# Self attention of a decoder kernel: the causal mask for the maxima, added by VectorE in place of TensorE

## The chip, the cores and the metric

One Trainium2 chip, one core. The metric is the device time of one execution in microseconds (us). TensorE does the matmuls, VectorE (DVE) and ScalarE (ACT) read PSUM, where TensorE writes, and SBUF; GpSimd (POOL) works in SBUF; SyncE (SP) issues the DMAs. Each engine runs its own list of instructions in order, and the engines wait for each other by semaphores.

## What is computed

A decoder of two layers over 32 rows of the batch, 100 tokens of 256 values each, 16 heads of 16 values. Each layer is a causal self attention, an attention to a context of 1444 keys and a feed-forward, each followed by a residual addition and a layer norm. The change touches the two causal self attentions alone. Cut to what matters:

```python
# layer 0: X is normed first; layer 1: x as it is
Q, K, V = split_heads(Xn @ Wq + bq), split_heads(Xn @ Wk + bk), split_heads(Xn @ Wv + bv)
scores = einsum('bhqd,bhkd->bhqk', Q, K) / sqrt(16)
causal = tril(ones((100, 100), dtype=bool))
A = softmax(where(causal, scores, -inf), axis=-1)
AV = einsum('bhqk,bhkd->bhqd', A, V)
x = layernorm(x + (merge_heads(AV) @ Wo + bo))
```

## The kernel before, in words

`self_attention_pass` runs twice, as attn0 (at some 25 to 310 us of the execution) and attn1 (some 1480 to 1780 us). A pass goes over the 32 rows of the batch; four rows stand written out in a loop body (BODY = 4), the first and last four outside the loop. The sixteen heads of a row make two units, s = 0 and s = 1, of eight heads each. In a unit the heads lie in the tile `score_ps` as four PSUM banks (slots, i) with two heads of 100 columns each (e): 100 queries by 800 columns. All of a pass's scores go through these same four banks.

A unit's softmax takes two computations of the scores. First the scores for the maxima, with the queries on the partitions: `scores_for_max` (L622) waits for the previous use of the banks (probs_ready), writes the mask with four bf16 matmuls (L628: the identity times `causal`, which holds 0 or -1e30), and adds the eight products of queries and keys into the same places (`scores`, L611, the matmuls L616; in f32 each is two instructions). On VectorE `take_max` (L772) reduces the 800 columns to eight maxima a query (L776, which gives max_taken) and writes their negatives into `neg_max` (L782, which gives neg_ready). TensorE turns them (`turn_neg`, L647), VectorE adds them to the queries (`less_max`, L790, which gives less_ready), and `scores_for_probs` (L633) computes the scores again with keys on the partitions, the maximum already taken off, into the same banks. It waits for less_ready, and for max_taken of the unit after it, whose scores for the maxima stood in the banks just before. ScalarE takes the exponential (L529), GpSimd sets to zero what lies ahead of the diagonal (L449), and TensorE applies the result to the values (`apply`, L662).

The order of the work is written by hand in `step` of each engine. TensorE, for row b: scores for the maxima (b, 1); apply (b-1, 1); project_out (b-2) (L693); scores for the probabilities (b, 0); turn_neg (b, 1); a projection of later rows (L608 with the transposes L583, or L593); scores for the maxima (b+1, 0); apply (b, 0); turn_out (b-1) (L675); scores for the probabilities (b, 1); turn_neg (b+1, 0); another projection (L593 or L608); turn_mixed (b-1) (L682). VectorE, for row b: take_max (b, 1); residual_moments (b-2) (L808 the residual addition, L811 to L814 the moments); less_max (b, 1); the norm's moments of row b+4, in attn0 alone (L757 to L760); take_max (b+1, 0); normalize (b-1) (L798, L799); scale_rows (b-2) (L818); less_max (b+1, 0); norm_rows (b+4) (L769, in attn1 the copy L766).

The tile `turn_ps` is shared: turn_neg writes it, less_max reads it, project_out writes it, and the residual addition L808 reads it. So turn_neg (b, 1) waits for summed_done of row b-2 too.

Of the kernel before, what the change touches and what calls it, by code (L numbers as in the profile page):

```python
# [8 lines left out]
ALU = mybir.AluOpType  # L9
# [56 lines left out]
def after(engine, sem, count):  # L66

    if not isinstance(count, int) or count > 0:
        engine.wait_ge(sem, count)
# [201 lines left out]
def self_attention_pass(nc, prefix, x_tokens, constants, weights, following):  # L271
# [22 lines left out]
    with ExitStack() as stack:  # L294
# [9 lines left out]
        k_kept = [mem.sbuf(f"k_kept{p}", [128, KD, 2, PAIR, SEQ]) for p in range(2)]  # L304
        q_less = [mem.sbuf(f"q_less{s}", [128, 2, SEQ]) for s in range(KD)]
        row_max = mem.sbuf("row_max", [SEQ, 2, SLOTS])
        neg_max = [mem.sbuf(f"neg_max{s}", [SEQ, 2 * 128]) for s in range(KD)]
# [30 lines left out]
        v_done, v_copied, v_ready = mem.sem("v_done"), mem.sem("v_copied"), mem.sem("v_ready")  # L338
        max_scores, max_taken, neg_ready = mem.sem("max_scores"), mem.sem("max_taken"), mem.sem("neg_ready")
        neg_turned, less_ready = mem.sem("neg_turned"), mem.sem("less_ready")  # L340
        prob_scores, probs_ready, applied = mem.sem("prob_scores"), mem.sem("probs_ready"), mem.sem("applied")
# [32 lines left out]
        with nc.Block() as block:  # L374
# [199 lines left out]
            def _(pe):  # L574
# [36 lines left out]

                def scores(left, right, masked):

                    for e in range(2):
                        for i in range(SLOTS):
                            last = nc.tensor.matmul(score_ps[0:SEQ, i, e * SEQ:(e + 1) * SEQ],  # L616
                                                    left(e)[OUT_ROWS * i:OUT_ROWS * (i + 1), :],
                                                    right(e)[OUT_ROWS * i:OUT_ROWS * (i + 1), :], start=not masked,
                                                    stop=(not masked or e == 1))
                    return last  # L620

                def scores_for_max(b, s, r, j):  # L622

                    parity = (r // PAIR) % 2
                    pe.wait_ge(qk_ready, KD * pair_of(j, r) + s + 1)
                    after(pe, probs_ready, KD * (b - 1) + s + 1 if not number(b) or b >= 1 else 0)
                    for i in range(SLOTS):
                        nc.tensor.matmul(score_ps[0:SEQ, i, 0:2 * SEQ], ident_bf[0:SEQ, 0:SEQ],  # L628
                                         causal[:, :, :].rearrange("p e s -> p (e s)"), start=True, stop=False)
                    scores(lambda e: q_kept[parity][:, s, e, r % PAIR, :],  # L630
                           lambda e: k_all[parity][:, s, r % PAIR, :], True).then_inc(max_scores, 1)

                def scores_for_probs(b, s, r):  # L633
# [3 lines left out]
                    scores(lambda e: k_kept[parity][:, s, e, r % PAIR, :],  # L637
                           lambda e: q_less[s][:, e, :], False).then_inc(prob_scores, 1)

# [107 lines left out]
            def _(dve):  # L747
# [24 lines left out]
                def take_max(b, s):  # L772

                    dve.wait_ge(max_scores, KD * b + s + 1)
                    after(dve, neg_ready, KD * b + s)
                    nc.vector.tensor_reduce(row_max[:, :, :].rearrange("q e i -> q i e"),  # L776
                                            score_ps[0:SEQ, :, 0:2 * SEQ].rearrange("q i (e k) -> q i e k", e=2),
                                            AX.X, ALU.max).then_inc(max_taken, 1)
                    dve.wait_ge(max_taken, KD * b + s + 1)
                    after(dve, neg_turned, KD * (b - 1) + s + 1 if not number(b) or b >= 1 else 0)  # L780
# [2182 lines left out]
```

## Time and profile before

| | us |
|---|---|
| median of 3 runs | 3202.64 (3200.53 to 3202.68) |
| the profiled execution, its time | 3197.57 |
| its span | 3195.9 |
| TensorE, matmuls busy | 2985.9 (93%) |
| VectorE busy | 2279.4 (71%) |
| ScalarE busy | 1708.8 (53%) |
| GpSimd busy | 1440.4 (45%) |

The page gives the busy time of each engine over the span, and the same in 40 slices. A matmul's end is modelled, so what counts of TensorE is the distance between starts. The groups of instructions by line give the duration of one; the timeline gives starts in us from the span's start, and in square brackets how long the engine sat idle and who is taken to have released it ("issue": nothing that the profile shows). The windows give busy time and the granted clock of TensorE (1.00 is 2.4 GHz, 0.50 is 1.2 GHz) in a stretch.

### The profile page before, as it was taken

The page shows a single profiled execution, that of the slowest core. Times are in us where ns is not written, and L with a number is a line of the kernel's source. Part 1 is how long each engine was busy: PE and PEld are TensorE (multiplying, and loading weights), DVE is VectorE, ACT ScalarE, POOL GpSimd, SP SyncE. Part 2 cuts the span into 40 slices and gives each one's busy share as a digit, 9 for nine tenths or more (in the row PEclk, how much of TensorE's full clock was granted, in tenths as well). Part 3 has the DMA queues.
Part 4 walks back from the last instruction along what each step waited for, and adds up shares of the span by engine and source line. Part 5 has one row for each costly group of instructions (what it writes and reads, how often), then busy time and mean ns, then how long its engine had stood idle before and what let it go on. Part 6 is the DMA issues. An engine that isn't in the chain of part 4 may idle for free. (4 is left out here: it accounts for less than half of the span.)

```text
span 3195.9 us, 101882 instructions
## 1 busy us (share of the span) xinstructions
PE 2985.9 (93%) x36269; PEld 2080.8 (65%) x36288; DVE 2279.4 (71%) x3920; ACT 1708.8 (53%) x3314; POOL 1440.4 (45%) x2287
## 2 busy tenths in 40 slices
PE   7999899999989999996999799999999999999898
PEld 5777555555645656565777577777777777776455
DVE  4666699999955555553555688888888888886466
ACT  4555566666611111112555377777777777777443
POOL 3554578778720000002444344454445444443565
PEclk9999899999999999997999799999999999999899
DMA  5000388888850000006000177877777777875010
GB/s 132 1 0 1 97 212 224 219 221 217 219 169 14 14 12 2 9 10 143 3 0 1 43 166 174 179 180 173 175 180 178 173 174 179 180 174 121 32 52 31
DMA packets 207304, 358.20 MB, mean 112 GB/s; under 512 B 36472, under 2 KB 162600, under 8 KB 199500
## 3 DMA queue, kind: packets, MB, share of 16 engines
q1 hardware_dynamic: 205884, 355.48, 45.9%
q8 instruction: 71, 1.16, 0.2%
q10 hardware_dynamic: 1296, 1.12, 0.1%
q14 instruction: 53, 0.43, 0.0%
HBM read 264.72 MB, written 85.07 MB: 109 GB/s over the span
## 5 line engine op out<-in xcount | busy, mean ns | idle before, releaser
L2795 DVE TENSOR_REDUCE cross_part_max<-cross_max_ps 100x2 f32<-100x960 f32 (+1 forms) x768 | 867.6, 1157 | 157.9 <-PE cross_max_ps L2698 91.3
L2608 ACT ACTIVATE cross_probs<-cross_prob_ps 124x400 f32<-124x400 f32 x1536 | 735.8, 504 | 255.4 <-PE cross_prob_ps L2713 227.8
L2713 PE MATMUL cross_prob_ps<-cross_query_op,cross_key_op 99*128 99x100 bf16 x6144 | 545.8, 209 | 6.8 <-ACT cross_probs L2608 1.6
L2713 PEld LDWEIGHTS cross_prob_ps<-cross_query_op,cross_key_op 99*128 99x128 bf16 x6144 | 376.1, 97 | 219.6 <-ACT cross_probs L2608 105.3
L2694 PE MATMUL cross_max_ps<-cross_key_op,cross_query_op 96*100 96x480 bf16 (+1 forms) x1536 | 462.8, 373 | 2.1 <-DVE cross_part_max L2795 2.1
L2729 PE MATMUL cross_out_ps<-cross_probs,cross_values 120*32 120x100 f32 x12288 | 345.1, 252 | 19.8 <-ACT cross_out_t L2615 16.1
L1061 ACT ACTIVATE moe_tanh_g<-moe_gate_ps 128x512 f32<-128x512 f32 (+1 forms) x112 | 61.8, 552 | 464.2 <-PE moe_up_ps L1114 461.3
L2729 PEld LDWEIGHTS cross_out_ps<-cross_probs,cross_values 120*32 120x32 f32 x12288 | 260.6, 110 | 52.9 <-issue 23.0
L776 DVE TENSOR_REDUCE attn_row_max<-attn_score_ps 100x8 f32<-100x800 f32 x128 | 127.1, 993 | 200.5 <-PE attn_score_ps L616 198.6
L1048 POOL TENSOR_TENSOR moe_rstd<-moe_var_eps,shared_minus_half 128x4 f32<-128x4 f32 x7 | 7.1, 1011 | 536.1 <-DVE moe_var_eps L1266 536.1
L2466 POOL TENSOR_TENSOR cross_neg_parts<-cross_neg_max,cross_zeros 100x4 bf16<-100x4 f32 x128 | 26.9, 210 | 480.2 <-DVE cross_neg_max L2807 480.2
L1941 POOL TENSOR_TENSOR memory_parts<-memory_rest,memory_parts 128x1464 bf16<-128x1464 f32 x63 | 228.0, 3618 | 5.0
L1939 POOL TENSOR_TENSOR memory_parts<-memory_rest,memory_zeros 128x1464 bf16<-128x1464 f32 x63 | 166.6, 2644 | 119.4 <-DVE memory_rest L2179 119.4
L529 ACT ACTIVATE attn_probs_t<-attn_score_ps 100x800 f32<-100x800 f32 x128 | 107.2, 838 | 202.0 <-PE attn_score_ps L616 202.0
L423 POOL TENSOR_TENSOR attn_x_bias<-layer_x_tokens,attn_bias_o 100x4 f32<-100x4 f32 (+1 forms) x252 | 82.5, 328 | 283.0 <-ACT attn_probs_t L529 282.7
L2108 PE MATMUL memory_out_ps<-memory_keys,memory_probs_t 120*100 120x256 f32 (+1 forms) x768 | 205.9, 379 | 1.8 <-DVE memory_summed L2213 1.8
L2466 POOL TENSOR_TENSOR cross_values<-cross_keys,cross_zeros 120x704 f32<-120x704 f32 (+1 forms) x256 | 206.2, 827 | 0.0
L1237 DVE SCALAR_TENSOR_TENSOR moe_gated<-moe_tanh_g,moe_gate_ps 128x512 f32<-128x512 f32 (+1 forms) x112 | 70.6, 630 | 169.8 <-ACT moe_tanh_g L1061 164.6
L1978 ACT ACTIVATE memory_mask_bias<-memory_mask_row,memory_hidden_bias 1x1320 bf16<-1x1320 uint8 x31 | 186.0, 6001 | 0.4 <-POOL memory_mask_bias L1927 0.4
L2085 PE MATMUL memory_score_ps<-memory_keys_t,memory_x_t 128*100 128x480 f32 (+1 forms) x384 | 181.0, 594 | 0.0
L2694 PEld LDWEIGHTS cross_max_ps<-cross_key_op,cross_query_op 96*100 96x100 bf16 x1536 | 153.7, 127 | 35.5 <-issue 7.0
L2071 PE MATMUL memory_turn_ps<-shared_ident,memory_keys 120*128 120x120 f32 (+1 forms) x768 | 128.9, 293 | 42.5 <-DVE memory_keys_t L2163 42.4
(258 smaller groups left out, 6234.6 us busy)
## 6 DMA issues: line engine op xcount, KB each, us to landing
cross_key_op<-key_parts SPq DMA_DIRECT2D x384, 183.0 KB, 2.8
key_parts<-memory_parts SPq DMA_DIRECT2D x567, 122.0 KB
cross_key_op<-key_parts SPq DMA_DIRECT2D x384, 122.0 KB, 2.8
memory_keys<-in_ctx SPq DMA_DIRECT2D x32, 1320.0 KB
cross_keys<-in_ctx SPq DMA_DIRECT2D x32, 1320.0 KB
cross_key_op<-key_parts SPq DMA_DIRECT2D x384, 61.0 KB, 3.4
memory_keys<-in_ctx SPq DMA_DIRECT2D x32, 124.0 KB
cross_keys<-in_ctx SPq DMA_DIRECT2D x32, 124.0 KB
```

The lines of the kernel that those rows point to most:

```text
L1939: chain(nc.gpsimd.tensor_tensor(out=columns(parts[pp][:, 1, k, :, :]), in0=columns(rest[:, k, :, :]), in1=zeros[:, :].to_broadcast([128, w ...
L1941: nc.gpsimd.tensor_tensor(out=columns(parts[pp][:, 2, k, :, :]), in0=columns(rest[:, k, :, :]), in1=columns(parts[pp][:, 1, k, :, :]), op= ...
L1978: nc.scalar.activation(mask_bias[p % 2][:, 0:body].rearrange("o (t p) -> o p t", p=TILE), flags[:, 0:body].rearrange("o (p t) -> o p t", p ...
L2071: last = nc.tensor.transpose(bank[:, n * TILE:n * TILE + rows], every_second(keys[p][0:rows, t, :], k), ident[0:rows, 0:rows])
L2085: last = nc.tensor.matmul(score_ps[0:SEQ, c, 0:width], x_t[:, k, :], keys_t[p % 2][:, k, c, 0:width], start=False, stop=(k == KD - 1))
L2108: last = nc.tensor.matmul(out_ps[0:SEQ, 0:DIM], probs_t[0:rows, t, :], keys[p][0:rows, t, :], start=(t == 0), stop=(t == TILES - 1))
L2466: return nc.gpsimd.tensor_tensor(out=out, in0=in_, in1=nothing.to_broadcast(list(out.shape)), op=ALU.add)
L2608: nc.scalar.activation(probs[:, (CHUNKS * g + c) % 2, i, :], prob_ps[0:LAST, i % 2, 0:FOUR_Q], ACT.Exp, scale=SCALE).then_inc(probs_ready, 1)
L2694: last = nc.tensor.matmul(max_ps[0:SEQ, 2 * pair + i, 0:chunk_width(c)], query_op[0:STACK, h, :], key_op[g][0:STACK, c, 2 * pair + i, 0:ch ...
L2713: last = nc.tensor.matmul(target, key_op[g][:, c, i, n * TILE:n * TILE + FULL], query_op[:, FOUR * g + i, :], start=(t < TILES - 1), stop= ...
L2729: last = nc.tensor.matmul(out_ps[OUT_ROWS * i:OUT_ROWS * (i + 1), SEQ * g:SEQ * (g + 1)], values[0:rows, t, g, VALUE * i:VALUE * i + OUT_R ...
L2795: nc.vector.tensor_reduce(part_max[:, h:h + 2, c], max_ps[0:SEQ, 2 * pair:2 * pair + 2, 0:chunk_width(c)], AX.X, ALU.max).then_inc(max_tak ...
```

## The change

The four mask matmuls of a unit go. VectorE instead adds the mask to the scores in a tensor_tensor from PSUM to a new SBUF tile `seen` (100 queries by 4 slots by 200), with `causal` broadcast over the slots; the reduction reads `seen`. max_taken, which frees the PSUM banks, is now given by the addition; a new semaphore max_ready stands between the reduction and the negation. The scores matmuls are no longer accumulated on something.

```diff
--- before.py
+++ after.py
@@ -303,6 +303,7 @@
         k_all = [mem.sbuf(f"k_all{p}", [128, KD, PAIR, SEQ]) for p in range(2)]
         k_kept = [mem.sbuf(f"k_kept{p}", [128, KD, 2, PAIR, SEQ]) for p in range(2)]
         q_less = [mem.sbuf(f"q_less{s}", [128, 2, SEQ]) for s in range(KD)]
+        seen = mem.sbuf("seen", [SEQ, SLOTS, 2 * SEQ])
         row_max = mem.sbuf("row_max", [SEQ, 2, SLOTS])
         neg_max = [mem.sbuf(f"neg_max{s}", [SEQ, 2 * 128]) for s in range(KD)]
         v_raw = mem.sbuf("v_raw", [SEQ, DIM])
@@ -337,6 +338,7 @@
         qk_done, qk_ready = mem.sem("qk_done"), mem.sem("qk_ready")
         v_done, v_copied, v_ready = mem.sem("v_done"), mem.sem("v_copied"), mem.sem("v_ready")
         max_scores, max_taken, neg_ready = mem.sem("max_scores"), mem.sem("max_taken"), mem.sem("neg_ready")
+        max_ready = mem.sem("max_ready")
         neg_turned, less_ready = mem.sem("neg_turned"), mem.sem("less_ready")
         prob_scores, probs_ready, applied = mem.sem("prob_scores"), mem.sem("probs_ready"), mem.sem("applied")
         past_ready = mem.sem("past_ready")
@@ -609,14 +611,13 @@
                                                 start=(k == 0), stop=(k == KD - 1))
                     last.then_inc(v_done, 1)
 
-                def scores(left, right, masked):
+                def scores(left, right):
 
                     for e in range(2):
                         for i in range(SLOTS):
                             last = nc.tensor.matmul(score_ps[0:SEQ, i, e * SEQ:(e + 1) * SEQ],
                                                     left(e)[OUT_ROWS * i:OUT_ROWS * (i + 1), :],
-                                                    right(e)[OUT_ROWS * i:OUT_ROWS * (i + 1), :], start=not masked,
-                                                    stop=(not masked or e == 1))
+                                                    right(e)[OUT_ROWS * i:OUT_ROWS * (i + 1), :], start=True, stop=True)
                     return last
 
                 def scores_for_max(b, s, r, j):
@@ -624,18 +625,15 @@
                     parity = (r // PAIR) % 2
                     pe.wait_ge(qk_ready, KD * pair_of(j, r) + s + 1)
                     after(pe, probs_ready, KD * (b - 1) + s + 1 if not number(b) or b >= 1 else 0)
-                    for i in range(SLOTS):
-                        nc.tensor.matmul(score_ps[0:SEQ, i, 0:2 * SEQ], ident_bf[0:SEQ, 0:SEQ],
-                                         causal[:, :, :].rearrange("p e s -> p (e s)"), start=True, stop=False)
                     scores(lambda e: q_kept[parity][:, s, e, r % PAIR, :],
-                           lambda e: k_all[parity][:, s, r % PAIR, :], True).then_inc(max_scores, 1)
+                           lambda e: k_all[parity][:, s, r % PAIR, :]).then_inc(max_scores, 1)
 
                 def scores_for_probs(b, s, r):
                     parity = (r // PAIR) % 2
                     pe.wait_ge(less_ready, KD * b + s + 1)
                     pe.wait_ge(max_taken, UNITS if number(b) and b == LAST_ROW else KD * b + s + 2)
                     scores(lambda e: k_kept[parity][:, s, e, r % PAIR, :],
-                           lambda e: q_less[s][:, e, :], False).then_inc(prob_scores, 1)
+                           lambda e: q_less[s][:, e, :]).then_inc(prob_scores, 1)
 
                 def turn_neg(b, s):
 
@@ -773,10 +771,14 @@
 
                     dve.wait_ge(max_scores, KD * b + s + 1)
                     after(dve, neg_ready, KD * b + s)
+                    nc.vector.tensor_tensor(out=seen[:, :, :], in0=score_ps[0:SEQ, :, 0:2 * SEQ],
+                                            in1=causal[:, :, :].rearrange("p e s -> p (e s)").unsqueeze(1)
+                                            .to_broadcast([SEQ, SLOTS, 2 * SEQ]), op=ALU.add).then_inc(max_taken, 1)
+                    dve.wait_ge(max_taken, KD * b + s + 1)
                     nc.vector.tensor_reduce(row_max[:, :, :].rearrange("q e i -> q i e"),
-                                            score_ps[0:SEQ, :, 0:2 * SEQ].rearrange("q i (e k) -> q i e k", e=2),
-                                            AX.X, ALU.max).then_inc(max_taken, 1)
-                    dve.wait_ge(max_taken, KD * b + s + 1)
+                                            seen[:, :, :].rearrange("q i (e k) -> q i e k", e=2),
+                                            AX.X, ALU.max).then_inc(max_ready, 1)
+                    dve.wait_ge(max_ready, KD * b + s + 1)
                     after(dve, neg_turned, KD * (b - 1) + s + 1 if not number(b) or b >= 1 else 0)
                     spread = neg_max[s][:, HD:HD + 2 * (128 - HD)].rearrange("q (e w) -> q e w", e=2)
                     nc.vector.tensor_scalar(spread[:, :, 0:3 * OUT_ROWS + 1:OUT_ROWS], row_max[:, :, :], -1.0, None,
```

## Rows read from the trace of the kernel before

**Rows 1.** The page, part 1: busy time, share and instructions of each engine.
```profile
PE 2985.9 (93%) x36269; PEld 2080.8 (65%) x36288; DVE 2279.4 (71%) x3920; ACT 1708.8 (53%) x3314; POOL 1440.4 (45%) x2287
```

**Rows 2.** Windows: busy time by engine, TensorE's granted clock, DMA share, GB/s.
```profile
20.00:40.00 20.00, 14.60 (x140) 11.53 (x140) 5.60 (x13) 5.43 (x11) 2.26 (x4) 0.74 0.97 214
160.00:220.00 60.00, 58.23 (x882) 45.23 (x877) 40.96 (x117) 34.65 (x72) 30.39 (x59) 1.00 0.00 0
320.00:340.00 20.00, 12.92 (x45) 7.93 (x43) 6.29 (x16) 4.98 (x6) 9.44 (x14) 0.57 0.00 0
1510.00:1520.00 10.00, 8.17 (x123) 6.64 (x116) 6.25 (x12) 5.77 (x13) 7.51 (x9) 1.00 0.08 19
```

**Rows 3.** The tile of the scores: counts and durations (min/median/max, ns).
```profile
L628 PE MATMUL attn_score_ps<-shared_causal,shared_ident_bf x512: 247/249/374, 25.8 to 1766.3; 100*100 100x200 bf16 x171
L776 DVE TENSOR_REDUCE attn_row_max<-attn_score_ps x128: 992/993/995, 27.1 to 1767.1; 100x8 f32<-100x800 f32 x128
```

**Rows 4.** Timeline of attn0 around one row: start, duration (us), engine, line.
```profile
157.24 0.51 PE L628 MATMUL attn_score_ps<-shared_causal,shared_ident_bf 100*100 100x200 bf16 x4
...
157.67 0.61 PE L616 MATMUL attn_score_ps<-attn_k_all,attn_q_kept 32*100 32x100 f32 x16
...
158.35 0.99 DVE L776 TENSOR_REDUCE attn_row_max<-attn_score_ps 100x8 f32<-100x800 f32 x1 [1.23 <-PE attn_score_ps L616]
...
159.75 0.61 PE L616 MATMUL attn_score_ps<-attn_q_less,attn_k_kept 32*100 32x100 f32 x16
160.02 0.43 DVE L808 TENSOR_TENSOR attn_summed<-attn_turn_ps,attn_x_bias 100x256 f32<-100x256 f32 x1 [0.46 <-PE attn_turn_ps L693]
...
160.54 0.36 PE L647 MATMUL attn_turn_ps<-shared_ident,attn_neg_max 100*128 100x100 f32 x2 [0.18 <-issue]
...
161.96 0.51 PE L628 MATMUL attn_score_ps<-shared_causal,shared_ident_bf 100*100 100x200 bf16 x4
...
162.31 0.15 DVE L760 TENSOR_SCALAR attn_var_eps<-attn_mean_var 100x1 f32<-100x1 f32 x1
...
162.39 0.61 PE L616 MATMUL attn_score_ps<-attn_k_all,attn_q_kept 32*100 32x100 f32 x16
...
163.07 0.99 DVE L776 TENSOR_REDUCE attn_row_max<-attn_score_ps 100x8 f32<-100x800 f32 x1 [0.61 <-PE attn_score_ps L616]
...
164.10 0.18 DVE L782 TENSOR_SCALAR attn_neg_max<-attn_row_max 100x8 f32<-100x8 f32 x1
...
164.12 0.61 PE L616 MATMUL attn_score_ps<-attn_q_less,attn_k_kept 32*100 32x100 f32 x16
164.18 0.26 DVE L798 RECIPROCAL attn_inv_sum<-attn_wide_ps 100x16 f32<-100x16 f32 x1
...
164.66 0.39 PE L647 MATMUL attn_turn_ps<-shared_ident,attn_neg_max 100*128 100x100 f32 x2
...
166.44 0.51 PE L628 MATMUL attn_score_ps<-shared_causal,shared_ident_bf 100*100 100x200 bf16 x4
```

**Rows 5.** Timeline, TensorE alone, cut so that single matmuls can be told apart.
```profile
159.01 0.59 PE L693 MATMUL attn_turn_ps<-attn_wo,attn_mixed_t 128*100 128x256 f32 x2
...
159.22 0.59 PE L693 MATMUL attn_turn_ps<-attn_wo,attn_mixed_t 128*100 128x256 f32 x2
```

**Rows 6.** Groups of VectorE by line and shape: busy us, mean ns, idle before.
```profile
L2195 DVE TENSOR_REDUCE memory_part_max<-memory_score_ps 100x1 f32<-100x484 f32 x32 | 20.9, 652 | 0.0
...
L1621 DVE TENSOR_TENSOR qffn_total<-qffn_total,qffn_x_res 128x512 f32<-128x512 f32 x12 | 14.0, 1164 | 0.4
...
L1597 DVE TENSOR_TENSOR qffn_x_rest<-qffn_xt_ps,qffn_x_parts 128x1024 f32<-128x1024 f32 x6 | 7.3, 1218 | 1.8 <-ACT qffn_x_parts L1486 1.8
...
L1204 DVE TENSOR_REDUCE moe_rank<-moe_greater 128x32 f32<-128x256 f32 x6 | 2.5, 420 | 0.2
```

**Rows 7.** Timeline of attn1: the scores for the maxima and the turning after.
```profile
1613.69 0.61 PE L616 MATMUL attn_score_ps<-attn_k_all,attn_q_kept 32*100 32x100 f32 x16
...
1616.67 0.36 PE L647 MATMUL attn_turn_ps<-shared_ident,attn_neg_max 100*128 100x100 f32 x2 [0.30 <-issue]
```

## The prediction

> **What bounds the kernel now.** I read the page first, for where TensorE is the busy engine [rows 1]; then the windows of the two self attention passes, since the change touches nothing else; then the timeline of one row of the batch, which carries the whole argument. In the passes TensorE is busy 58.2 of 60 us at full clock, VectorE 41.0, ScalarE 34.7, GpSimd 30.4 [rows 2]. So TensorE's queue sets the pace, one batch row in 166.44 - 157.24 = 9.20 us (the rows of the other parity, which have a shorter projection at their end, are somewhat faster), and there are 32 rows in each of two passes. A row has two units (eight heads each): 128 reductions for the maxima and 512 mask matmuls in all, four to a unit [rows 3].
>
> The timeline shows more than a busy engine [rows 4]. In each unit TensorE leaves the maxima's scores (L616) for other work and comes back twice to something that VectorE must have done: to the scores for the probabilities, which overwrite the same banks and wait for max_taken, and to the turning of the negated maxima (L647), which waits for neg_ready. In the second unit printed the reduction ends at 163.07 + 0.99 = 164.06 and the scores start at 164.12: that wait is a tie already. L647 follows those scores with no wait for VectorE. In the first unit L647 waits for something else, the residual add L808 (160.02 + 0.43 = 160.45, L647 at 160.54), because both use turn_ps, and L808 stands behind take_max in VectorE's order. So VectorE's chain is hidden by very little.
>
> **What is removed.** Four bf16 mask matmuls ahead of the scores of each unit. From the first of them to the first L616 is 157.67 - 157.24 = 0.43 us. Not all of it goes. L616 works in tiles of 32 rows, and the change from full-array matmuls to such tiles costs something by itself: two L693 matmuls stand 0.21 apart, and from the third of the four to the next L616 are 159.75 - 159.22 = 0.53, which is 2 x 0.21 and 0.11 of change [rows 4, 5]. That 0.11 is in the 0.43 too, and stays, since what stands ahead of L616 then (turn_mixed, turn_x, project) is full-array as well. I take 0.43 - 0.11 = 0.32 us for a unit. Bounds: 0.43 if the change of tiling costs nothing behind a short transpose, 0.28 if it costs some 0.15. The Trainium skill, TensorEngine Tiling (Array Packing), section Key Properties, says that changing the tiling mode drains the engine; by it the 0.11 stays, and counting 0.43 instead would make the sum below 14 us smaller.
>
> **What is added.** One tensor_tensor of 100x800 per unit, PSUM and bf16 in, SBUF out. Nearest row: L1597, which reads f32 from PSUM and bf16 from SBUF, 1024 elements in 1218 ns; the smaller PSUM rows (L2195: 484 in 652 ns) lie on the same line, (1218 - 652) / 540 = 1.05 ns an element [rows 6]. So 800 take 1218 - 224 x 1.04 = 0.985 us. The reduction now reads SBUF. It took 993 ns from PSUM [rows 3]; from SBUF the one row of the same operation is L1204, 256 elements in 420 ns, and 420 + 544 x 1.04 = 986 ns. I take 0.985 for both. Bounds: 0.89 for the reduction, and 10% more for each. The Trainium skill, VectorE: DVE Perf Modes, section The TRN2 errata, gives VectorE a fixed cost of 58 cycles with an SBUF source against 120 with PSUM at 0.96 GHz; by that an estimate for the reduction is 0.89 us and the sum below would be 12 us smaller; L1204 speaks against it, as its fixed part, 420 - 267 = 153 ns, is that of the PSUM rows.
>
> **What is moved.** max_taken is now given by the add, which ends as long after the scores as the reduction did (0.985 against 0.99). So the scores for the probabilities are not held up, nor ScalarE's exponentials and GpSimd's masks behind them. But neg_max, and L808 behind it, come one reduction and one semaphore step later (from reduction to L782 is 164.10 - 164.06 = 0.04). Behind L647 in TensorE's order stand the projections, the next unit's scores, everything; so each delay there stops the engine.
>
> **The sum, by the distance between two points of TensorE's order** [rows 4].
> First unit of a row, from L616 for the maxima to L647. Before: 160.54 - 157.67 = 2.87. After: VectorE starts 158.35 - 157.67 = 0.68 after L616; add 0.985, step 0.04, reduction 0.985, step 0.04, then L808 starts 0.08 after L782's start (independent neighbours overlap: 164.10 to 164.18), so at 2.81, takes 0.43, and 0.09 to L647. That is 3.33: +0.46.
> Second unit: before 164.66 - 162.39 = 2.27. After: 0.68 + 0.985 + 0.04 + 0.985 + 0.04 + 0.17 (L782) + 0.08 = 2.98: +0.71.
> From L647 to the next L616 for the maxima, twice a row: -0.32 each.
> A row: 0.46 + 0.71 - 0.64 = +0.53 us. TensorE would then stand idle about 0.7 us in each unit, some 85% busy.
>
> What hides the rest, and whether it still does: after L808 VectorE runs to the end of L760 (162.31 + 0.15), 2.44 after L808's start; in the new row this is 2.81 + 2.44 = 5.25 after L616, and the next add is due 3.33 + 1.42 + 0.11 + 0.68 = 5.54 after it. So 0.29 us of cover remains; if it went, each 0.1 beyond it would cost 0.1 a row, 3 us in the first pass (the second has no norm at that place). VectorE's load rises from 41.0/60 x 9.0 = 6.15 us a row by 2 x 0.985 to 8.1 of some 9.5, 85%, and is not itself the bound. The removed PSUM writes and the new tile seen cost nothing else; no DMA is touched.
>
> Over the kernel: 64 rows x 0.46 = 29.4; in the second pass every other row had L647 later already (1616.67 - 1613.69 = 2.98, not 2.87 [rows 7]), so less 16 x 0.11 = 1.8; rows 0 and 1 of a pass have no L808 to wait for, less 0.4; 64 x 0.71 = 45.4; less 128 x 0.32 = 41.0. Together +31.6. At a pass's opening the clock is partly the lower one (0.74 on average from 20 to 40 us [rows 2]): there TensorE's own work hides the chain and the removed matmuls save double, so I take off 2. Result +30 us: 3197.6 + 30 = 3227.6 against the profiled execution. Its time lies 5 us under the median of the runs; on the median, 3202.6 + 30 = 3232.6.
>
> **The rivals.**
> (a) TensorE's saving survives whole, as VectorE has a third of its time idle: 128 x 0.32 = 41 less, 3162. It decides where the chain is shorter than TensorE's work between the same points, 2.27 us in the second unit; the chain is 2.98, and only a reduction of under 0.27 us would do. Chance 0.03.
> (b) Out of SBUF the reduction runs at two elements a step: 0.15 + 0.42 = 0.57. Then both distances shrink by 0.415: 2.92 (+0.05) and 2.57 (+0.30), less 0.64, -0.29 a row: -19 us, 3184. L1204, from SBUF at the full step, speaks against it. Chance 0.04.
> (c) Both small terms fall well: 0.43 saved and a reduction of 0.89. A row +0.53 - 0.22 - 0.19 = +0.12, +8 us, 3210; a little more of the same is no change. Chance 0.08.
> (d) VectorE suffers beside GpSimd in SBUF. L1621 (two SBUF inputs, 512 elements) took 1164 ns, where L1597's line gives 1218 - 512 x 1.04 = 685 [rows 6]. The add and the reduction have one SBUF input each, like L808, which keeps its 0.43 here. With 10% on both, 0.2 x 128 = 25 us more: 3258. Chance 0.10.
> (e) With 85% of activity the granted clock falls: a row's 8 us of TensorE's work would double, hundreds of us. A stretch at 82% had 1.00, one at 65% had 0.57 [rows 2]. Chance 0.03.
> The forecast, +15 to +45 us, has the remaining 0.72. The range takes in most of (c) and (d): 3212 to 3258. What a measurement can tell from no change is about 0.2%, 6.4 us: faster 0.07 (a, b), same 0.07 (the lower part of c), slower 0.86.
>
> **What would show it.** Right: L647 waits on VectorE (neg_max in the second unit, summed in the first) in nearly every unit, 0.6 to 0.8 us each; L616 for the maxima to L647 is 3.3 and 3.0 us; the add and the reduction near 0.985; L616 for the probabilities follows the add by 0.06; L616 stands 0.3 closer to what preceded the masks; the row takes about 9.7 us. Wrong: L647 without waits (a); a reduction near 0.57 (b); L616 directly behind the transposes (c); durations over 1.05 (d); a clock under 1.00 in mid-pass (e); or a new wait of the add for VectorE's own queue, if the 0.29 of cover is less than I think.

## The result, and the profile after

The changed kernel takes 3239.62 us (median of four runs, 3235.96 to 3243.73), against 3201.59 us for the kernel before in the same runs (3195.06 to 3202.68). The ratio is 1.0119, with a 95% interval of 1.0106 to 1.0132: slower by 38 us. The profiled execution took 3238.81 us, with a span of 3237.0 us against 3195.9 before, so the traces differ by 41.1 us.

The page, part 1, of the kernel after (the line that answers to [rows 1]):

```profile
PE 2951.3 (91%) x35776; PEld 2038.0 (63%) x35776; DVE 2425.4 (75%) x4048; ACT 1708.9 (53%) x3314; POOL 1452.7 (45%) x2287
```

TensorE has 34.6 us less to do (2985.9 - 2951.3) and the kernel is 41 us longer. VectorE has 146 us more.

Windows of the kernel after, the same stretch as in [rows 2]: busy time of TensorE, its weight loads, VectorE, ScalarE and GpSimd, then the granted clock, the DMA share and GB/s:

```profile
160.00:220.00 60.00, 50.38 (x768) 37.94 (x762) 51.81 (x122) 32.59 (x69) 29.60 (x56) 1.00 0.00 0
```

TensorE fell from 58.23 to 50.38 busy us of 60, VectorE rose from 40.96 to 51.81. The granted clock stayed at 1.00 (the 2.4 GHz level) at 84% busy. Neither engine is full now. That is the sign of a chain that goes to and fro between them.

The tile of the masked scores in the kernel after (answers to [rows 3]; min/median/max in ns):

```profile
L774 DVE TENSOR_TENSOR attn_seen<-attn_score_ps,shared_causal x128: 975/992/993, 26.5 to 1809.4; 100x800 f32<-100x800 f32 x128
L778 DVE TENSOR_REDUCE attn_row_max<-attn_seen x128: 987/987/991, 27.6 to 1810.4; 100x8 f32<-100x800 f32 x128
```

Two passes over the same 800 elements, each as long as the one before. Now the waits of attn0, from 60 to 290 us (who waits for whom: us in all, times, longest):

```profile
PEld attn_turn_ps L645 <- DVE attn_neg_max L784: 41.2, 47, 1.2
PE attn_turn_ps L645 <- DVE attn_neg_max L784: 34.0, 47, 1.0
```

Before, the turning (L647 there, L645 now) had no wait of this kind. Now TensorE stands still ahead of it in 47 of 47 units of the stretch, 34.0 / 47 = 0.72 us each.

The timeline of attn0 after, over the same stretch of time as [rows 4] and somewhat further. The kernel is behind by then, so its units stand one row earlier in the pass; the unit of 162.39 in [rows 4] is here the last one, whose add starts at 172.71. Lines moved: the scores L616 are L618, the turning L647 is L645, the reduction L776 is the add L774 and the reduction L778, L782 is L784, L808 is L810:

```profile
157.68 0.61 PE L618 MATMUL attn_score_ps<-attn_k_all,attn_q_kept 32*100 32x100 f32 x16
...
158.36 0.99 DVE L774 TENSOR_TENSOR attn_seen<-attn_score_ps,shared_causal 100x800 f32<-100x800 f32 x1 [0.76 <-PE attn_score_ps L618]
...
159.39 0.99 DVE L778 TENSOR_REDUCE attn_row_max<-attn_seen 100x8 f32<-100x800 f32 x1
...
159.74 0.61 PE L618 MATMUL attn_score_ps<-attn_q_less,attn_k_kept 32*100 32x100 f32 x16
160.41 0.18 DVE L784 TENSOR_SCALAR attn_neg_max<-attn_row_max 100x8 f32<-100x8 f32 x1
...
160.58 0.42 DVE L810 TENSOR_TENSOR attn_summed<-attn_turn_ps,attn_x_bias 100x256 f32<-100x256 f32 x1
...
161.11 0.36 PE L645 MATMUL attn_turn_ps<-shared_ident,attn_neg_max 100*128 100x100 f32 x2 [0.76 <-DVE attn_neg_max L784]
...
162.78 0.61 PE L618 MATMUL attn_score_ps<-attn_k_all,attn_q_kept 32*100 32x100 f32 x16
...
163.46 0.99 DVE L774 TENSOR_TENSOR attn_seen<-attn_score_ps,shared_causal 100x800 f32<-100x800 f32 x1 [0.45 <-PE attn_score_ps L618]
...
164.49 0.99 DVE L778 TENSOR_REDUCE attn_row_max<-attn_seen 100x8 f32<-100x800 f32 x1
...
164.51 0.61 PE L618 MATMUL attn_score_ps<-attn_q_less,attn_k_kept 32*100 32x100 f32 x16
...
165.51 0.18 DVE L784 TENSOR_SCALAR attn_neg_max<-attn_row_max 100x8 f32<-100x8 f32 x1
165.59 0.25 DVE L800 RECIPROCAL attn_inv_sum<-attn_wide_ps 100x16 f32<-100x16 f32 x1
...
165.74 0.39 PE L645 MATMUL attn_turn_ps<-shared_ident,attn_neg_max 100*128 100x100 f32 x2 [0.62 <-DVE attn_neg_max L784]
...
167.10 0.61 PE L618 MATMUL attn_score_ps<-attn_k_all,attn_q_kept 32*100 32x100 f32 x16
...
172.71 0.99 DVE L774 TENSOR_TENSOR attn_seen<-attn_score_ps,shared_causal 100x800 f32<-100x800 f32 x1 [0.28 <-PE attn_score_ps L618]
```

The reader can repeat the forecast's two distances. First unit, 161.11 - 157.68 = 3.43 us (before 2.87). Second unit, 165.74 - 162.78 = 2.96 (before 2.27). The scores for the probabilities are not later: 159.74 - 157.68 = 2.06 and 164.51 - 162.78 = 1.73, as before. TensorE's stretches from the turning to the next scores are shorter: 167.10 - 165.74 = 1.36, where the unit at the same place of the loop had 1.70 before (table below; in [rows 4] the two stretches are of other places). The profile names only L784 as what ended the wait of the first unit, but L784 had ended at 160.59. The turning started at 161.11, 0.11 after the end of the residual add L810 (161.00).

Taken over both passes, from the starts of TensorE's instructions alone (medians of units 16 to 55 of each pass, counted from 0; four rows are eight units):

```
                           before             after
scores to turning, 2nd     2.27               2.96
scores to turning, 1st     2.85 to 2.90       3.42 to 3.43, one in four 3.67
turning to next scores     1.70/1.85/2.22/2.02  1.36/1.50/1.87/1.67
eight units, attn0/attn1   36.12 / 36.21      38.59 / 38.60
first to last scores       283.84 / 287.38    303.63 / 307.93
```

The four values of a stretch belong to four units in a row, the one after a second unit first. The two passes are 19.8 and 20.6 us longer, 40.3 of the 41.1 us. In attn1 every fourth first unit before had 2.97, the others 2.85 to 2.89.

### The profile page after: what moved, and what is told of

Same layout as the page of the kernel before. It is cut to its first block and busy times, and to the rows that moved or that the text cites. A ratio compares the mean times of both kernels' runs of the same rounds, so it can differ in the third digit from the quotient of the medians.

```text
span 3237.0 us, 101005 instructions
## 1 busy us (share of the span) xinstructions
PE 2951.3 (91%) x35776; PEld 2038.0 (63%) x35776; DVE 2425.4 (75%) x4048; ACT 1708.9 (53%) x3314; POOL 1452.7 (45%) x2287
## 5 line engine op out<-in xcount | busy, mean ns | idle before, releaser
L774 DVE TENSOR_TENSOR attn_seen<-attn_score_ps,shared_causal 100x800 f32<-100x800 f32 x128 | 126.9, 991 | 115.1 <-PE attn_score_ps L618 115.1
L1116 PE MATMUL moe_gate_ps<-moe_x_t,moe_wg 128*128 128x512 f32 (+1 forms) x392 | 166.8, 548 | 1.4 <-DVE moe_hidden_t L1241 1.4
```

Of the source, the lines that this page charges most:

```text
L1116: last = nc.tensor.matmul(ps[:, u % 2, 0:tokens(g)], w[e][:, k, f * 128:(f + 1) * 128], x_t[p][:, k, 0:tokens(g)], start=(k == 0), stop=(k ...
```

## The experiments

The theory: each unit is a chain from the scores over VectorE to the turning, the added pass lengthens it by about a microsecond less what was spare, TensorE waits there because everything stands behind the turning in its queue, and the removed matmuls give back a third of a microsecond per unit at another place. The first rival: the price is in what the added pass does to VectorE and its neighbours as a whole (VectorE's load, SBUF shared with GpSimd), not in that wait.

### Both masks at once

The changed kernel with the four matmuls put back as well. The mask is then added twice to the scores from which the maxima are taken.

```
+                    for i in range(SLOTS):
+                        nc.tensor.matmul(score_ps[0:SEQ, i, 0:2 * SEQ], ident_bf[0:SEQ, 0:SEQ],
+                                         causal[:, :, :].rearrange("p e s -> p (e s)"), start=True, stop=False)
                     scores(lambda e: q_kept[parity][:, s, e, r % PAIR, :],
-                           lambda e: k_all[parity][:, s, r % PAIR, :]).then_inc(max_scores, 1)
+                           lambda e: k_all[parity][:, s, r % PAIR, :], True).then_inc(max_scores, 1)
```

> The changed kernel with the four mask matmuls put back ahead of the scores (the mask is then added twice, so the maxima are those of doubly masked scores, which are the same). My theory: TensorE stands still in each unit until VectorE's add, reduction and negation are through, a chain that starts only behind the scores, so the masks lie ahead of the chain and nothing hides them: the distances from the scores to the turning stay at 3.43 and 2.96 us, the distance from the turning to the next scores grows by 0.34, and the kernel takes 128 x 0.345 = 44 us more than the changed one, some 3283 us (+82 on the kernel before). Rival: TensorE's idle 0.6 to 0.8 us in each unit soaks the masks up, as idle time elsewhere in the trace does; then it stays within 5 us of the changed kernel, 3240.

Measured: 3283.92 us, ratio to before 1.0264 [1.0247, 1.0282]. TensorE and the scores' tile in the timeline of attn0 (here the turning is L649 and the masks are L630):

```profile
172.81 0.61 PE L618 MATMUL attn_score_ps<-attn_k_all,attn_q_kept 32*100 32x100 f32 x16
173.49 0.99 DVE L778 TENSOR_TENSOR attn_seen<-attn_score_ps,shared_causal 100x800 f32<-100x800 f32 x1 [0.79 <-PE attn_score_ps L618]
...
175.77 0.39 PE L649 MATMUL attn_turn_ps<-shared_ident,attn_neg_max 100*128 100x100 f32 x2 [0.62 <-DVE attn_neg_max L788]
...
177.03 0.51 PE L630 MATMUL attn_score_ps<-shared_causal,shared_ident_bf 100*100 100x200 bf16 x4
...
177.47 0.61 PE L618 MATMUL attn_score_ps<-attn_k_all,attn_q_kept 32*100 32x100 f32 x16
```

From scores to turning 175.77 - 172.81 = 2.96, as in the changed kernel. From turning to the next scores 177.47 - 175.77 = 1.70 against 1.36 there. So the masks on TensorE cost 0.34 us a unit even when TensorE has waits elsewhere: 3283.92 - 3239.62 = 44.3 us, over 128 units 0.346 each. The saving is on the path in full, and lies outside the chain. The distance between the first mask and the first L618 is 0.44 here; some 0.09 of it stays when the masks go.

### No mask at all

The kernel before without the four matmuls and with nothing in their place: the mask is left out of the maxima, which are then taken over all 100 keys.

```
-                    for i in range(SLOTS):
-                        nc.tensor.matmul(score_ps[0:SEQ, i, 0:2 * SEQ], ident_bf[0:SEQ, 0:SEQ],
-                                         causal[:, :, :].rearrange("p e s -> p (e s)"), start=True, stop=False)
```

> The kernel before with the four mask matmuls left out and nothing put in their place (the maxima are then taken over all 100 keys, the future ones too). My theory: TensorE's order is what binds, VectorE's single reduction stays just hidden, each unit saves 0.345 us: 128 x 0.345 = 44 us less, some 3158 us, with the distances from scores to turning still 2.87 and 2.27. Rival: the kernel before was at its limit in VectorE's chain already (its scores for the probabilities wait for the reduction to 0.06 us), so that the masks' time is given back in waits: then the saving is well under half, above 3180 us.

Measured: 3170.70 us, 0.9908 [0.9892, 0.9925], 29.5 us under the 3200.18 of before. That misses the expectation by 13 us: only two thirds of the 44 us came. The stretches after the turning did shrink by 0.345 in every unit, but eight units are 34.24 us, not 36.12 - 2.76 = 33.36. The timeline of attn0 shows what is late instead (L659 applies the probabilities, L449 is their mask on GpSimd, L529 the exponential):

```profile
165.57 0.84 ACT L529 ACTIVATE attn_probs_t<-attn_score_ps 100x800 f32<-100x800 f32 x1 [0.23 <-PE attn_score_ps L616]
...
166.74 0.91 POOL L449 TENSOR_SCALAR_AFFINE_SELECT attn_probs_t<-attn_probs_t 100x800 f32<-100x800 f32 x1
166.80 0.61 PE L616 MATMUL attn_score_ps<-attn_k_all,attn_q_kept 32*100 32x100 f32 x16
...
167.70 0.55 PE L659 MATMUL attn_out_ps<-attn_probs_t,attn_v_ones 100*32 100x100 f32 x16 [0.29 <-POOL attn_probs_t L449]
```

In half of the rows TensorE now reaches the probabilities of the unit before ahead of GpSimd, and the first unit's distance becomes 3.22 to 3.24 us in place of 2.87. That is 0.7 of the 0.88 us that eight units are short of; the rest is one second unit in four, 2.43 in place of 2.27. The kernel before was near this limit already. There GpSimd's mask ended at 157.27 + 0.91 = 158.18, and TensorE came to it at 158.23:

```profile
157.27 0.91 POOL L449 TENSOR_SCALAR_AFFINE_SELECT attn_probs_t<-attn_probs_t 100x800 f32<-100x800 f32 x1
...
158.23 0.55 PE L662 MATMUL attn_out_ps<-attn_probs_t,attn_v_ones 100*32 100x100 f32 x16
```

So even a mask that costs nothing is worth 29.5 us here, and the added pass costs 3239.62 - 3170.70 = 68.9 us over this kernel.

### The turning later in TensorE's order

If the wait at the turning is the cost, it should go when TensorE has work ahead of the turning. In each unit the next pair's projection, which needs nothing of VectorE's chain, goes first:

```
                     scores_for_probs(b, 0, r)
-                    turn_neg(b, 1)
                     if r % PAIR == 0:
                         project_values(b + 1, 1, p)
                         if following:
                             turn_x(p + 1)
                     elif following:
                         project(p + 1, 1)
+                    turn_neg(b, 1)
...
                     scores_for_probs(b, 1, r)
-                    if ahead:
-                        turn_neg(b + 1, 0)
...
                         project_values(b + 1, 0, p + 1)
+                    if ahead:
+                        turn_neg(b + 1, 0)
                     if back:
                         turn_mixed(b - 1)
```

> The changed kernel with one difference: TensorE turns the negated maxima after the projection that followed the turning, in both units, instead of before it. My theory is that the loss is the place of the wait, not VectorE's load: with 0.9 to 1.4 us of TensorE's work moved ahead of the wait, the waits for neg_max and for the residual addition go. Walking the row: attn1 about 8.3 us a row, attn0 about 9.1, where VectorE's queue is then the limit (its add starts late, behind the norm's moments); 9.65 now. Together some 60 us less than the changed kernel, 3180 us, below the kernel before. Rival: the two extra microseconds a row of VectorE cost what they cost wherever TensorE waits: it stays within 10 us of 3240.

Measured on the changed kernel: 3185.77 us, 0.9960 [0.9945, 0.9974]. That is 54 us under the changed kernel, and it is now faster than before. The timeline of attn0:

```profile
170.46 0.99 DVE L778 TENSOR_REDUCE attn_row_max<-attn_seen 100x8 f32<-100x800 f32 x1
...
171.48 0.18 DVE L784 TENSOR_SCALAR attn_neg_max<-attn_row_max 100x8 f32<-100x8 f32 x1
...
172.13 0.84 PE L595 MATMUL attn_pair_ps<-attn_x_t,attn_wk 128*128 128x200 f32 x4
...
172.81 0.34 PE L645 MATMUL attn_turn_ps<-shared_ident,attn_neg_max 100*128 100x100 f32 x2
173.07 0.61 PE L618 MATMUL attn_score_ps<-attn_k_all,attn_q_kept 32*100 32x100 f32 x16
...
174.35 0.99 DVE L774 TENSOR_TENSOR attn_seen<-attn_score_ps,shared_causal 100x800 f32<-100x800 f32 x1
...
175.40 0.61 PE L618 MATMUL attn_score_ps<-attn_q_less,attn_k_kept 32*100 32x100 f32 x16 [0.66 <-DVE attn_seen L774]
```

The turning has no wait, with the same add and reduction of 0.99 us on VectorE. This fells the rival, by which it would have stayed within 10 us of 3240. The added work isn't free in this order either. A new wait shows: the add started 174.35 - 173.07 = 1.28 after the scores, not 0.68, since VectorE's queue held it, and the scores for the probabilities waited 0.66 for it. The windows say the same, with VectorE at 54.37 of 60 us:

```profile
160.00:220.00 60.00, 54.81 (x837) 41.05 (x830) 54.37 (x127) 33.50 (x72) 32.45 (x62) 1.00 0.00 0
```

Eight units are 36.16 us in attn0 and 34.21 in attn1, whose VectorE has no layer norm at that place (by hand 9.1 and 8.3 us a row were expected; it is 9.04 and 8.55).

The same reordering on the kernel before asks whether the gain is the reordering's alone.

> The kernel before with the same reordering: the control. There only the wait behind the residual addition can go, some 0.18 to 0.3 us in one of two units: by my theory 64 x 0.2 = 13 us less, 3189 us. If the reordering itself is what gains, apart from the added chain, it gains as much here as in the changed kernel, some 60 us.

Measured: 3194.73 us, 0.9985 [0.9976, 0.9995]. It gains 5.5 us, less than half of the 13 expected, of a chain that was hardly waited for, against 54 in the changed kernel: attn1 is faster (35.37 for eight units, 36.21 before), attn0 isn't (36.36, 36.12 before), as its reduction now starts 0.94 after the scores and the scores for the probabilities wait 0.33 for it. So the reordering is worth little by itself. Its gain in the changed kernel is the wait that the added pass had made, and with that gone TensorE keeps a part of the 44 us that the masks took. The part is small: in the late order the change alone is worth 3194.73 - 3185.77 = 9.0 us.

### The change in one unit of each row

The add in unit s = 0 alone (the second one printed), the masks kept on TensorE for s = 1:

```
+                    if s != 0:
+                        for i in range(SLOTS):
+                            nc.tensor.matmul(score_ps[0:SEQ, i, 0:2 * SEQ], ident_bf[0:SEQ, 0:SEQ],
...
+                    if s == 0:
+                        nc.vector.tensor_tensor(out=seen[:, :, :], in0=score_ps[0:SEQ, :, 0:2 * SEQ],
...
+                    else:
+                        nc.vector.tensor_reduce(row_max[:, :, :].rearrange("q e i -> q i e"),
+                                                score_ps[0:SEQ, :, 0:2 * SEQ].rearrange("q i (e k) -> q i e k", e=2),
+                                                AX.X, ALU.max).then_inc(max_taken, 1)
```

> The change made in unit 0 of each row alone (heads 0 to 7, whose turning TensorE reaches behind turn_out and the scores for the probabilities); unit 1 keeps its mask matmuls. My theory prices the two waits apart: in unit 0 the distance from the scores to the turning grows from 2.27 to 2.96 us and 0.345 is saved, so 64 x 0.345 = 22 us more than the kernel before, some 3222 us. Rival: what costs is VectorE's load as a whole, which is then half as high and still under TensorE's, so that it costs nothing or gains the 22 us of the masks left out: 3200 or less.

Measured: 3225.34 us, 1.0079 [1.0062, 1.0095]. Eight units of attn0 take 37.50, 1.38 more than before. The forecast's step with the measured terms gives 4 x (0.69 - 0.345) = 1.38.

The other half, with s = 1 in place of s = 0:

> The change made in unit 1 of each row alone, whose turning stands behind the residual addition. My theory: the distance from the scores to the turning grows from 2.85 to 3.43 (by 0.11 less in every other row of attn1), 0.345 is saved: 60 x 0.57 less 1.8 less 22 = 10 us, and the longer way of VectorE at each end of the loop body, 0.24 in 14 rows, 3 more: some 3213 us. The two halves together should give the 38 us of the whole change, but for the 5 us of the one long stall of VectorE beside GpSimd in attn1 (3.7 us at its fourth row), which may or may not recur. Rival as for the other unit: 3200 or less.

Measured: 3219.65 us, 1.0064 [1.0048, 1.0081]. Eight units take 37.23, 1.11 more. 1.38 + 1.11 = 2.49, against 2.47 for both. The costs of the two units add up. The step gives 3 x 0.56 + 0.80 - 4 x 0.345 = 1.10 for this half. The forecast had +0.71 for the second and +0.46 for the first, and that order holds: the first unit costs less since L810 had already held up its turning. The times over before, 26.1 and 20.4 us, make 46.4 together, more than 38.0. The two passes don't show that surplus: from their first scores to their last they are together 26.8 us longer than before with the add in s = 0 and 14.1 with it in s = 1, which makes 40.9, against 40.3 for the whole change. So it lies outside the two passes, in stages that these edits leave as they were. Those stages differ from trace to trace, by up to 5.5 us among all eleven; why is open.

### Towards a faster version

In attn0 the late add stood behind less_max and norm_moments in VectorE's order. less_max waits for the later turning, so norm_moments can go ahead of it, on top of the late turning:

```
                     residual_moments(b - 2)
-                    less_max(b, 1, r)
                     if norm_ahead:
                         norm_moments(b + AHEAD)
+                    less_max(b, 1, r)
```

> The changed kernel with the late turning, and with the norm's moments of a later row (attn0 alone) ahead of less_max of unit 1 in VectorE's order. With the late turning less_max waits for TensorE 0.2 us in most rows, and in attn0 the next add then starts about 0.6 us after its scores are there, so that the scores for the probabilities wait up to 0.66 us. My theory: the moments fill the wait, the add starts 0.1 to 0.25 earlier in each row of attn0: 3 to 8 us less than the late turning alone, some 3180 us. Rival: VectorE's queue in attn0 is full, and no order of it helps: 3186.

Measured: 3179.23 us, 0.9932 [0.9916, 0.9949]: 20 us under before and 60 under the changed kernel. Eight units of attn0 are 35.27 (36.16 without this step), and TensorE is back at 56.10 of 60 us:

```profile
160.00:220.00 60.00, 56.10 (x846) 42.46 (x847) 55.13 (x128) 34.72 (x75) 32.65 (x62) 1.00 0.00 0
```

VectorE at 55.13 of 60 suggests that half of the masks might be better left with TensorE. With the add in s = 0 alone:

> The mask by VectorE in unit 0 alone, with the late turning and the moments ahead of less_max. If what limits the late turning is VectorE's queue in attn0 (busy 54.3 of 60 us) and the way of unit 1 through ScalarE and GpSimd back to apply, then one addition a row fewer frees both, at the price of 0.345 us of masks: walked a row of attn0 takes 8.5 to 8.65 us (8.99 with both additions), one of attn1 about 8.5 (8.7): 15 to 20 us less than the late turning alone, some 3168 us. Rival: the masks of unit 1 come back in full, 22 us, and nothing else changes: 3205.

Measured: 3191.64 us, 0.9972 [0.9961, 0.9984]. A miss, by 24 us. Eight units are 35.48 in both passes. VectorE's relief works (the scores for the probabilities follow at 1.72 to 2.12 us in the second unit of attn0, where they took 2.02 to 2.51), but it is worth no more than the masks cost in attn0, and nothing in attn1:

```profile
163.91 0.34 PE L650 MATMUL attn_turn_ps<-shared_ident,attn_neg_max 100*128 100x100 f32 x2
164.08 0.33 PE L685 MATMUL attn_wide_ps<-shared_ident,attn_mixed 100*128 100x100 f32 x2
164.25 0.51 PE L631 MATMUL attn_score_ps<-shared_causal,shared_ident_bf 100*100 100x200 bf16 x4
...
164.69 0.61 PE L618 MATMUL attn_score_ps<-attn_k_all,attn_q_kept 32*100 32x100 f32 x16
```

From turning to scores is 0.78 us here, 0.44 in the version with both additions, and in the other rows 1.03 and 1.44 to 1.47 (0.69 and 0.96 to 0.99 there). In those TensorE waits at turn_mixed (L685) for VectorE's normalize (L812), which stands behind the longer chain of s = 0; the weight load shows it:

```profile
172.11 0.42 DVE L812 TENSOR_TENSOR attn_mixed<-attn_wide_ps,attn_inv_sum 100x256 f32<-100x256 f32 x1
...
172.58 0.20 PEld L685 LDWEIGHTS attn_wide_ps<-shared_ident,attn_mixed 100*128 100x128 f32 x2 [0.22 <-DVE attn_mixed L812]
```

That wait is in both versions, so the masks come on top of it.

With the add in s = 1 alone the chain ahead of normalize is the short one:

> As the late turning with the moments first, but the mask by VectorE in unit 1 alone and by TensorE in unit 0. With unit 0 on VectorE, TensorE waited for the normalization, which stands behind that unit's longer chain in VectorE's order, and the masks of unit 1 came on top (35.5 us for four rows in both passes, where both additions take 35.3 in attn0 and 34.2 in attn1). My theory: the other way round the normalization is early, the masks of unit 0 lie where they help the way from the scores through ScalarE and GpSimd to apply, and what is left is that way in unit 1, some 0.35 us in half the rows: 34.5 for four rows in both passes, 3176 us, a little below both additions. Rival: which unit has the addition makes no difference, only their number does: 3191 us.

Measured: 3181.39 us (3174.48 to 3187.46), 0.9946 [0.9928, 0.9964]. The gap after the second unit is 0.44 in every row, but the masks are back ahead of the second unit (0.61 for 0.27), and the first unit's distance is 4.23 in every other row. Eight units are 34.89 and 34.66, against 35.27 and 34.17 with both additions. The two can't be told apart: their intervals overlap. The rival's 3191 lies above all its runs, so it does matter which unit has the addition.

## Why the prediction was right, and which terms were off

The direction and the mechanism held, and the result of +38 us (on the profiled execution +41) lies in the range; the likeliest value was +30. Step by step:

**What bounds the kernel.** Held. The ties that [rows 4] showed, the scores for the probabilities 0.06 after the reduction and the first unit's turning 0.09 after L808, are where the time went. The late turning showed it from the other side.

**What is removed.** The term was 0.32 us a unit; measured 0.345, by the gaps and by the 44.3 us of the double mask. The change of tiling costs 0.085, not 0.11. The Trainium skill, TensorEngine Tiling (Array Packing), section Key Properties, has such a change drain the engine, and the 0.085 us that stayed agrees. Over 128 units this is 3.2 us to the good.

**What is added.** 0.985 each; measured 0.992 and 0.987. The bound of 0.89 for the reduction from SBUF did not come: 987 ns against 993 from PSUM [rows 3]. L1204 [rows 6] had told it rightly, and rivals (b) and (c) fell with that. The estimate of 0.89 took the 58 cycles from the table in the Trainium skill, VectorE: DVE Perf Modes, section The TRN2 errata. The same section says below the table that this row under-predicts and that the measured fixed term is about 150 cycles; an estimate with that, (800 + 150) cycles at 0.96 GHz, is 0.99 us. The 987 ns here agree with it and not with the table's row.

**What is moved.** max_taken comes no later: distances to the scores for the probabilities are 2.06 and 1.72 to 1.73, as before. Held.

**Second unit.** +0.71 forecast, 2.96 - 2.27 = +0.69 measured.

**First unit.** The mis-sized term. The forecast let L810 start 0.08 after L784, as L798 does after L782 in [rows 4]; it started 0.17 after it (160.41 to 160.58). So the distance is 3.42 to 3.43, not 3.33. Over the 60 units that have this add it is 60 x 0.09 = 5.4 us. And once per round of the loop, one first unit in four, the distance is 3.67: there VectorE's add starts 0.76 after the scores, L784 1.13 after the reduction and L810 0.23 after L784. That adds 0.24 x 12 = 2.9 us (six units in each pass) that the sum did not have. The late starts were there before, in VectorE's rows at the same place of the loop, but were nearly hidden behind TensorE's work. Added up from the traces over both passes, the first units are 41.3 us longer (forecast 29.4 - 1.8 - 0.4 = 27.2), the second units 43.5 (45.4), and the stretches from the turning to the next scores 42.3 shorter (41.0, and part of the 2 below). So nearly all of the miss is in the first units.

**The deductions.** For attn1 1.8 was taken off, as if every other first unit had had 2.98; it was one in four (2.97), half as much, 0.9. For the passes' openings 2 was taken off for the low clock. The first 16 units became not shorter but longer: by 5.64 us in attn0 (78.89 - 73.25) and 6.83 in attn1 (83.16 - 76.33), where the steady rate would have given 4.94. That is +0.7 and +1.9 in place of -2. In attn1 2.5 us of it are a wait behind a stall of VectorE and GpSimd (below), without which it would be -0.6. So the saving of 2 at the openings did not come; the runs put about nothing in its place, and the stall on top.

**The sum again**, with measured sizes, for eight steady units of attn0: first units 3 x 0.56 + 0.80 = 2.48, second units 4 x 0.69 = 2.76, gaps -8 x 0.345 = -2.76; together +2.48, where 38.59 - 36.12 = 2.47 was measured. The forecast's own terms give 4 x 0.46 + 4 x 0.71 - 8 x 0.32 = 2.12.

**VectorE's cover.** It was to shrink to 0.29 us in attn0. The add at 172.71 shows [0.28 <-PE attn_score_ps L618]: VectorE was free 0.28 us ahead of the scores. It held, for the same unit as in the forecast; other units have 0.24 to 0.76. The reorderings then used it up (174.35 in the late turning).

**The rivals.** (a) did not come: the saving was real and the chain ate it. (d), 10% on both operations beside GpSimd, did not come on the add and the reduction. (e) did not come: 1.00 at 50.38 of 60 us.

## What to carry to other kernels

Where two engines hand one tile to and fro, measure the distance between two points of the pacing engine's own order and add the new operation to the part of it that is waited for: an engine that is 32% idle has no spare time in a chain. Work moved off the busiest engine is worth its time only if what waits for the other engine can be put behind independent work; the same change cost 38 us in the old order and gained 9 in the one with the late turning, each against the kernel with the masks on TensorE in that order. The best version, 20 us under the kernel before, also has the moments moved, and no run shows what the masks on TensorE would give with that order. And look one step on: when TensorE got faster by the masks, a third of the gain was lost, most of it in waits for GpSimd's mask of the probabilities.

## What the hardware showed that was not expected

**VectorE and GpSimd beside each other.** The layer norm's last step, L767 of 256 elements, took 0.40 us before and has a median of 0.72 in attn0 after; the copy L764 in attn1 went from 0.28 to a median of 0.72; GpSimd's mask L451 went from 0.91 to 1.04 when they met. The timeline of attn0 after shows one of each:

```profile
166.35 1.04 POOL L451 TENSOR_SCALAR_AFFINE_SELECT attn_probs_t<-attn_probs_t 100x800 f32<-100x800 f32 x1
...
166.82 0.72 DVE L767 TENSOR_SCALAR attn_normed<-layer_x_tokens,attn_mean_var,attn_rstd 100x256 f32 x1
...
171.00 0.91 POOL L451 TENSOR_SCALAR_AFFINE_SELECT attn_probs_t<-attn_probs_t 100x800 f32<-100x800 f32 x1
```

The second L451 meets no such operation and takes its 0.91. The delayed VectorE chain moved L767 under GpSimd's mask: from 60 to 290 us none of the 25 met it before, and 23 of 24 do after. The Trainium skill, GPSIMD Engine Reference, section 1 (Specifications), has the two share SBUF interfaces, with contention when VectorE runs in a two-port mode or reads two SBUF inputs. Both operations read one tensor. At one element a step 256 elements would take 0.15 + 256 x 1.04 ns = 0.42 us, an estimate from [rows 6]; the copy took 0.28 alone, so it ran faster than that, as two ports would let it. For L767, 0.40 alone, no run tells which condition it meets. The add and the reduction took no more than 0.99 in any of the 128 units. It is off the path here: in 127 of the 128 units VectorE was still idle when the scores for the add came.

**A mutual stall.** In attn1 after, VectorE's L820 and GpSimd's L451 started 0.1 us apart and both stood for about four microseconds:

```profile
1532.81 3.69 DVE L820 TENSOR_SCALAR layer_x_tokens<-attn_summed,attn_mean_var,attn_rstd 100x256 f32<-100x256 f32 x1
1532.91 4.35 POOL L451 TENSOR_SCALAR_AFFINE_SELECT attn_probs_t<-attn_probs_t 100x800 f32<-100x800 f32 x1
...
1538.34 3.42 POOL L217 MEMSET cross_values<- 124x3984 f32 x1
...
1539.36 2.43 DVE L784 TENSOR_SCALAR attn_neg_max<-attn_row_max 100x8 f32<-100x8 f32 x1
1539.47 2.33 DVE L810 TENSOR_TENSOR attn_summed<-attn_turn_ps,attn_x_bias 100x256 f32<-100x256 f32 x1
```

L820 takes 0.40 elsewhere. The pair is in the traces of all six kernels that have the add in s = 0 (late turning or not), and in none of the five that lack it. It happens once in each. Its price is on TensorE's line: the matmuls that apply these probabilities waited 2.51 us for L451.

```profile
1537.32 0.55 PE L660 MATMUL attn_out_ps<-attn_probs_t,attn_v_ones 100*32 100x100 f32 x16 [2.51 <-POOL attn_probs_t L451]
```

Why the add in s = 0 brings it is open; nothing was run for it. The memset beside it is another case: L784 and L810 took over 2 us during it, but so did L782 and L808 in the kernel before (2.62 and 2.21 us).

**Independent VectorE operations don't follow each other at one distance.** L800 starts 0.08 after L784, L810 0.17 after the same instruction, and 0.23 at the loop's edge. The 0.17 is the whole of L784 (160.41 + 0.18 = 160.59, L810 at 160.58), so L810 did not overlap it as L800 did. Why was not tried; it was the largest miss of the sum.
